# First cross-attention: exponentials of 1024 columns, first scores in three single banks, one output bank

## The edit

The second scores of two key-value heads go into a pair of banks and one exponential covers their 1024 columns; there are two such pairs (4 banks, before 2 single ones). The first scores get three single banks with a reduction of 512 columns for each head (before two pairs of banks with a reduction of 1024 each), and the output of pv gets one bank (before two). The second scores use 99 rows and no longer 128, so the rows behind are not cleared by GpSimd at the layer's beginning; and the split of the first tile's queries moves from GpSimd, behind the keys' preparation, to VectorE, ahead of it. The later tiles' split stays on GpSimd. The helper `qsplit` holds the same operations as the lines it replaces.

```diff
-    PT = [k.alloc([4, 4, P]) for _ in range(8)]
+    PT = k.alloc([8, 4, 512])
-    S1, S2, OB = k.banks(0, 2, 2), k.banks(4, 2), k.banks(6, 2)
+    S1, S2, OB = k.banks(0, 3), k.banks(3, 2, 2), k.banks(7, 1)
...
     def order():
+        yield "qsplit", 0, 0
         for t4 in range(4):
             yield "prep", 0, t4
             yield "prep2", 0, t4
-        yield "qsplit", 0, 0
         yield "qt", 0, 0
...
-                yield "second", i, 2 * j
-                yield "second", i, 2 * j + 1
+                yield "second", i, j
...
+    def qsplit(unit, by, i):
+        part = [qv[:, :, r, :] for r in range(6)]
+        sc, res = (a.rearrange("p (h d) -> p h d", d=16) for a in (qsc, qres))
+        by.wait_ge(pool if i > 1 else dve, "qparts", i - 1)
+        unit.tensor_scalar(qsc, k.X[:, i, :], 0.25, 1.0, ALU.mult, ALU.mult).then_inc(*by.done("qsc", i))
...
+        unit.tensor_copy(part[5], res).then_inc(*by.done("qparts", i))
...
             elif what == "first":
-                s1 = S1.take("s1", i, j, by=((dve, "mx", i, j),))
...
-                for u in range(2):
-                    h = 2 * j + u
-                    t = k.mm(s1[:, u, :], QS[i % 3][0:96, h, :], KS[b % 2][0:96, h // 4, :], True, True)
-                t.then_inc(*pe.done("s1", i, j))
+                for h in (2 * j, 2 * j + 1):
+                    s1 = S1.take("s1", i, h, by=((dve, "mx", i, h),))
+                    k.mm(s1, QS[i % 3][0:96, h, :], KS[b % 2][0:96, h // 4, :], True, True).then_inc(*pe.done("s1", i, h))
...
             elif what == "second":
-                v, t4 = tile(j)
                 bb = S2.take("s2", i, j, by=((act, "p", i, j),))
                 pe.wait_ge(dma, "mrow", i)
-                k.mm(bb, KS[b % 2][:, v, t4 * P:t4 * P + P], QS[i % 3][:, 4 * v:4 * v + 4, :].rearrange("p h n -> p (h n)"), True,
-                     True).then_inc(*pe.done("s2", i, j))
+                v, t4 = tile(2 * j)
+                for u in range(2):
+                    t = k.mm(bb[:, u, :], KS[b % 2][0:99, v + u, t4 * P:t4 * P + P],
+                             QS[i % 3][0:99, 4 * (v + u):4 * (v + u) + 4, :].rearrange("p h n -> p (h n)"), True, True)
+                t.then_inc(*pe.done("s2", i, j))
...
     def scalar():
...
-                    act.wait_ge(pe, "pv", i - 1, j // 4)
-                nc.scalar.activation(PT[v][:, t4].rearrange("p h n -> p (h n)"), S2.of("s2", i, j), ACT.Exp).then_inc(
-                    *act.done("p", i, j))
+                    act.wait_ge(pe, "pv", i - 1, j // 2)
+                nc.scalar.activation(PT[:, v:v + 2, t4, :], S2.of("s2", i, j), ACT.Exp).then_inc(*act.done("p", i, j))
...
     def vector():
+            if what == "qsplit" and i == 0:
+                qsplit(nc.vector, dve, 0)
...
             elif what == "first":
-                dve.wait_ge(pe, "s1", i, j)
-                nc.vector.tensor_reduce(MX[:, i % 2, 2 * j:2 * j + 2], S1.of("s1", i, j), AX.X, ALU.max, negate=True).then_inc(
-                    *dve.done("mx", i, j))
+                for h in (2 * j, 2 * j + 1):
+                    dve.wait_ge(pe, "s1", i, h)
+                    nc.vector.tensor_reduce(MX[:, i % 2, h:h + 1], S1.of("s1", i, h), AX.X, ALU.max, negate=True).then_inc(
+                        *dve.done("mx", i, h))
...
     def gpsimd():
+        nc.gpsimd.memset(kst[:, :, 96:128], 1.0).then_inc(*pool.done("kst0"))
         for buf in VA:
             nc.gpsimd.memset(buf[:, :, :, 16:32], 1.0).then_inc(*pool.done("ones"))
-        nc.gpsimd.memset(kst[:, :, 96:128], 0.0).then_inc(*pool.done("kst00"))
-        pool.wait_ge(pool, "kst00")
-        nc.gpsimd.memset(kst[:, :, 96:99], 1.0).then_inc(*pool.done("kst0"))
-        pool.wait_ge(pool, "kst0")
-        for buf in QS:
-            nc.gpsimd.memset(buf[96:128, :, :], 0.0).then_inc(*pool.done("qs0"))
-        pool.wait_ge(pool, "qs0")
...
-            elif what == "qsplit":
...
+            elif what == "qsplit" and i:
+                qsplit(nc.gpsimd, pool, i)
```

More of the change, by code:

```diff
@@ L757, in loads @@
             dma.start(sp, CX[:, 4 * b:4 * b + 4, :], ins["ctx_512"][b].rearrange("(t p) d -> p t d", p=P), "ctx", b)
-        sp.wait_ge(pool, "qs0")
         for i in range(NT):
@@ L762, in loads @@
             dma.start(sp, QS[i % 3][96:99, :, :], MT[i % 2][0:96, :], "mrow", i)
+    def qsplit(unit, by, i):
[3 more added lines that the diff above has]
+        unit.tensor_scalar(qsc, k.X[:, i, :], 0.25, 1.0, ALU.mult, ALU.mult).then_inc(*by.done("qsc", i))
+        by.wait_ge(by, "qsc", i)
+        by.wait_ge(pe, "qt", i - 1, 3) if i else None
+        unit.tensor_copy(part[0], sc).then_inc(*by.done("qhi", i))
+        by.wait_ge(by, "qhi", i)
+        unit.tensor_tensor(res, sc, part[0], ALU.subtract).then_inc(*by.done("qr1", i))
+        unit.tensor_copy(part[1], part[0]).then_inc(*by.done())
+        unit.tensor_copy(part[4], part[0]).then_inc(*by.done())
+        by.wait_ge(by, "qr1", i)
+        unit.tensor_copy(part[2], res).then_inc(*by.done("qmid", i))
+        by.wait_ge(by, "qmid", i)
+        unit.tensor_tensor(res, res, part[2], ALU.subtract).then_inc(*by.done("qr2", i))
+        unit.tensor_copy(part[3], part[2]).then_inc(*by.done())
+        by.wait_ge(by, "qr2", i)
+        unit.tensor_copy(part[5], res).then_inc(*by.done("qparts", i))
     def tensor():
@@ L767, in tensor @@
             if what == "prep2":
-                bb = S1.take("kt", i, j, by=((act, "ks", i, j),))[:, 0, :].bitcast(BF16).rearrange("p (h n) -> p h n", n=P)
+                bb = S1.take("kt", i, j, by=((act, "ks", i, j),)).bitcast(BF16).rearrange("p (h n) -> p h n", n=P)
                 pe.wait_ge(pool, "kparts", i, j)
@@ L773, in tensor @@
             elif what == "qt":
-                s1 = S1.take("qt", i, j, by=((act, "q", i, 2 * j + 1),))
-                pe.wait_ge(pool, "qparts", i)
+                pe.wait_ge(pool if i else dve, "qparts", i)
                 for u in range(2):
-                    bb = s1[:, u, :].bitcast(BF16).rearrange("p (h n) -> p h n", n=P)
+                    bb = S1.take("qt", i, j, u, by=((act, "q", i, 2 * j + u),)).bitcast(BF16).rearrange("p (h n) -> p h n", n=P)
                     for h in range(8):
@@ L781, in tensor @@
             elif what == "first":
-                s1 = S1.take("s1", i, j, by=((dve, "mx", i, j),))
                 pe.wait_ge(act, "q", i, 3)
                 pe.wait_ge(act, "ks", b, 3)
-                for u in range(2):
-                    h = 2 * j + u
-                    t = k.mm(s1[:, u, :], QS[i % 3][0:96, h, :], KS[b % 2][0:96, h // 4, :], True, True)
-                t.then_inc(*pe.done("s1", i, j))
+                for h in (2 * j, 2 * j + 1):
+                    s1 = S1.take("s1", i, h, by=((dve, "mx", i, h),))
+                    k.mm(s1, QS[i % 3][0:96, h, :], KS[b % 2][0:96, h // 4, :], True, True).then_inc(*pe.done("s1", i, h))
             elif what == "maxrows":
-                bb = S1.take("mr", i, by=((dve, "mr", i),))[:, 0, 0:64].bitcast(BF16)
+                bb = S1.take("mr", i, by=((dve, "mr", i),))[:, 0:64].bitcast(BF16)
                 pe.wait_ge(dve, "ms", i)
@@ L802, in tensor @@
                     ob = OB.take("o", i, j, by=((act, "ot", i, j),))
-                pe.wait_ge(act, "p", i, 16 * j + 4 * t4 + 3)
+                pe.wait_ge(act, "p", i, 8 * j + 2 * t4 + 1)
                 pe.wait_ge(pool, "ones")
@@ L806, in tensor @@
                 for v in range(4):
-                    p = PT[4 * j + v]
-                    t = k.mm(ob[32 * v:32 * v + 32, :], VA[b % 2][:, t4, 4 * j + v, :], p[:, t4].rearrange("p h n -> p (h n)"),
-                             t4 == 0, t4 == 3)
+                    t = k.mm(ob[32 * v:32 * v + 32, :], VA[b % 2][:, t4, 4 * j + v, :], PT[:, 4 * j + v, t4, :], t4 == 0, t4 == 3)
                 t.then_inc(*pe.done("pv", i, 4 * j + t4))
             elif what == "back":
-                bb = quad(S1.take("ott", i, j, by=((dve, "oa", i, j),))[:, 0, :])
+                bb = quad(S1.take("ott", i, j, by=((dve, "oa", i, j),)))
                 pe.wait_ge(act, "ot", i, j)
@@ L823, in scalar @@
                     act.wait_ge(pe, "pv", 4 * (i - 2) + 3, 7)
-                bb = S1.of("kt", i, j)[:, 0, :].bitcast(BF16).rearrange("p (h n) -> p h n", n=P)
+                bb = S1.of("kt", i, j).bitcast(BF16).rearrange("p (h n) -> p h n", n=P)
                 act.wait_ge(pool, "kst0")
@@ L827, in scalar @@
             elif what == "qt":
-                s1 = S1.of("qt", i, j)
                 for u in range(2):
@@ L832, in scalar @@
                         act.wait_ge(pe, "pv", i - 3, 7)
-                    bb = s1[:, u, :].bitcast(BF16).rearrange("p (h n) -> p h n", n=P)
+                    bb = S1.of("qt", i, j, u).bitcast(BF16).rearrange("p (h n) -> p h n", n=P)
                     nc.scalar.activation(QS[i % 3][0:96, 16 * j + 8 * u:16 * j + 8 * u + 8, :], bb[0:96], ACT.Copy).then_inc(
@@ L852, in vector @@
         for what, i, j in order():
```

(17 more changed lines are left out.)

## The computation

```python
def _L0_xattn_ref(q, k, v):
    NUM_Q_HEADS, NUM_KV_HEADS = 32, 8
    H, KV = NUM_Q_HEADS, NUM_KV_HEADS
    B, S, E = q.shape
    D, G = E // H, H // KV
    scale = math.sqrt(D)
    qh = q.reshape(B, S, KV, G, D).transpose(0, 2, 3, 1, 4)
    kh = k.reshape(B, S, KV, D).transpose(0, 2, 1, 3)
    vh = v.reshape(B, S, KV, D).transpose(0, 2, 1, 3)
    scores = jnp.einsum('bkgsd,bktd->bkgst', qh, kh) / scale
    weights = jax.nn.softmax(scores, axis=-1)
    out = jnp.einsum('bkgst,bktd->bkgsd', weights, vh)
    return out.transpose(0, 3, 1, 2, 4).reshape(B, S, E)
...
x = _layernorm(x + _L0_xattn_ref(x, ctx_512, ctx_512), axis=-1)
```

## The kernel as it stood

| what | value |
| --- | --- |
| time, median of 3 runs | 4991.47 us (4989.89 to 4992.49) |
| the profiled execution: its own time, its span | 4987.68 us, 4986.4 us |
| TensorE clock granted, mean of the span | 0.931 |
| first reductions (256), first and last start | 458.4 to 970.4 us |
| stretch 588 to 716 us of this layer: PE busy | 112.05 of 128 us |
| the same stretch: DVE busy | 95.99 us |
| the same stretch: ACT busy | 88.60 us |
| the same stretch: POOL busy | 33.05 us |
| the same stretch: granted TensorE clock | 0.99 |

### Its profile

The page is one execution under the profiler, slowest core; times in us unless marked ns, Lnnn a source line. Parts: engine busy times, 40 slices in busy tenths (PEclk is TensorE's granted clock), DMA queues, the critical chain, the costliest instruction groups (busy, mean ns, idle before and its releaser), DMA issues. The chain is left out here.

```text
span 4986.4 us, 64287 instructions
## 1 busy us (share of the span) xinstructions
PE 4345.5 (87%) x21143; PEld 2298.4 (46%) x21208; DVE 2952.2 (59%) x6491; ACT 1974.4 (40%) x4363; POOL 1699.2 (34%) x1862
## 2 busy tenths in 40 slices
PE   7996888899999858787799989759999998898688
PEld 6773222244445534454333333335555554343466
DVE  5875777668876987787256656633333332556622
ACT  1112666622112323666466676512212211455432
POOL 1324222101113864455011114455555554212411
PEclk9997999999999568899899999879999999899899
DMA  4330000020000001100012210039999887200000
GB/s 141 96 99 19 2 1 2 2 91 0 0 1 0 0 10 52 66 1 1 28 36 59 67 40 23 27 99 227 234 236 239 212 210 151 98 1 18 3 15 19
DMA packets 154393, 327.32 MB, mean 66 GB/s; under 512 B 25969, under 2 KB 39793, under 8 KB 152498
## 3 DMA queue, kind: packets, MB, share of 16 engines
q1 hardware_dynamic: 106370, 222.24, 13.6%
q0 software_dynamic: 46976, 100.56, 10.2%
q10 hardware_dynamic: 720, 0.40, 0.0%
HBM read 377.65 MB, written 79.30 MB: 92 GB/s over the span
## 5 line engine op out<-in xcount | busy, mean ns | idle before, releaser
L205 PE MATMUL ps<-arena 128*128 128x512 f32 (+15 forms) x16887 | 3791.0, 462 | 346.5 <-ACT arena L1786 54.0
L205 PEld LDWEIGHTS ps<-arena 128*128 128x128 f32 (+6 forms) x16952 | 1775.4, 170 | 2152.3 <-issue 1113.8
L210 PE MATMUL ps<-arena 128*128 128x128 f32 (+2 forms) x3232 | 425.1, 271 | 256.3 <-DVE arena L266 60.0
L210 PEld LDWEIGHTS ps<-arena 128*128 128x128 f32 (+2 forms) x3232 | 344.8, 140 | 448.4 <-issue 211.4
L2934 POOL DMA_INDIRECT moe_y<-arena x191 | 305.3, 1598 | 305.9 <-DVE arena L2903 236.7
L256 POOL TENSOR_SCALAR arena<-arena 128x1 f32<-128x1 f32 x160 | 51.7, 323 | 1035.8 <-DVE arena L250 958.0
L2474 DVE CUSTOM_DVE_ANT_0 arena<-ps,arena 128x384 f32<-128x384 f32 (+3 forms) x512 | 220.6, 487 | 283.2 <-PE ps L205 283.1
L867 DVE TENSOR_REDUCE arena<-ps 128x2 f32<-128x1024 f32 x256 | 303.7, 1218 | 86.1 <-PE ps L205 85.3
L2886 DVE SCALAR_TENSOR_TENSOR arena<-ps,arena 128x128 f32<-128x128 f32 x382 | 103.6, 313 | 409.6 <-ACT arena L2873 407.8
L2440 ACT ACTIVATE arena<-arena 128x384 f32<-128x384 f32 (+3 forms) x512 | 280.9, 550 | 163.4 <-DVE arena L2474 163.4
L2873 ACT ACTIVATE arena<-ps 128x192 f32<-128x192 f32 x191 | 63.1, 330 | 689.1 <-PE ps L205 689.1
(11 more groups left out here) (318 smaller groups left out, 4128.8 us busy)
## 6 DMA issues: line engine op xcount, KB each, us to landing
arena<-in_L_ffn_gu SPq DMA_DIRECT2D x191, 768.0 KB
arena<-in_L_ffn_dn SPq DMA_DIRECT2D x191, 256.0 KB
arena<-in_L_ffn_dn SPq DMA_DIRECT2D x191, 128.0 KB
arena<-in_L_ffn_w SPq DMA_DIRECT2D x64, 256.0 KB
moe_y<-arena SPq DMA_DIRECT2D x34, 256.0 KB
arena<-in_L_ffn_w_gate SPq DMA_DIRECT2D x32, 256.0 KB
arena<-in_L_ffn_w_up SPq DMA_DIRECT2D x32, 256.0 KB
arena<-in_L_ffn_w_down SPq DMA_DIRECT2D x32, 256.0 KB
```

What stands on the lines that cost most here:

```text
L205: return self.nc.tensor.matmul(out, lhsT, rhs, start=start, stop=stop, skip_group_check=True)
L210: return self.nc.tensor.transpose(out, in_, ident[0:n, 0:n])
```

## A guess before measuring

No engine was taken as full; TensorE, running in order, stood waiting on exponentials and reductions. Loop 52, last steps 6 and opening 11 us sum to 69 us saved, so 4922 us, range 4884 to 4960.

## Measured

About level: a run takes 0.26% less time than it did.

| what | before | after |
| --- | --- | --- |
| time, median of 12 runs | 4991.52 us (4989.89 to 4997.19) | 4979.57 us (4977.78 to 4981.08) |
| ratio, 95% interval | 1 | 0.9974 (0.9965 to 0.9983) |
| the profiled execution's span | 4986.4 us | 4978.8 us |
| first reductions, first and last start | 458.4 to 970.4 us | 446.1 to 961.9 us |
| the layer's last VectorE instruction starts | 1008.3 us | 997.7 us |

The kernel is 0.26% faster, 12 us, where 69 us were forecast. The first reduction starts 12.3 us earlier, and the layer ends 10.6 us earlier: the whole gain is there before the first score is reduced. Between the starts of the first and the last reduction the kernel before takes 512.0 us, the one after 515.8 us; a tile takes 33.2 us before and 33.4 after (mean of tiles 2 to 14, by the starts of their first reductions).

The account below looks back on a forecast made before the run.

Parts of the forecast that it names:

- the loop: The 236 steps behind the opening twenty, 14.75 tiles: 3.5 us saved of each tile's 33, together 52 us.
- The opening: Before the loop: GpSimd's clearing of 10.57 us goes and its query split leaves the path, 11 us saved.
- The step that failed: In the loop, two pairs of banks mostly remove TensorE's wait on the exponential, 0.38 us a step.
- VectorE's part: In the loop, split reductions cost about 1.5 us a tile, within slack; part of the freed time returns as reduction waits.
- The tail: The twenty last steps, without first scores, save 0.3 us each, some 6 us.
- The way to the slower side: Single-bank reductions and shorter lead make TensorE wait for VectorE each step: tile 35 us, about 5010 us; slower: 0.05.

## Looking back

### Why the prediction was wrong

The main cause: the loop kept its pace, 33.4 us a tile after and 33.2 before, because the change moved TensorE's waits and removed none: its weight loads waited 48.9 us in 128 for exponentials and reductions before, and 51.6 after. The 12 us that were measured are the layer's opening: with the new opening alone, and all banks as before, the kernel took 4973.7 us, 0.9972 of the time before, where the whole change stands at 0.9974. That the kernel is faster at all, as was forecast, rests on this opening and not on the loop, from which 52 of the 69 us were to come.

- **The opening was forecast at 11 us, and was right.** The first reduction started at 446.1 and no longer at 458.4 us. The casts beside GpSimd's clearing fell from as much as 3.17 us to 0.23, and the split of the first tile's queries went into the time in which the context is loaded.
- **The step that failed: that two pairs of banks would make the wait on the exponential "mostly go", 3.5 us of a tile's 33.** The loads of the second scores did stop waiting (2.4 us in 128, before 23.5), but TensorE runs in order, and the next thing in its order, pv (the matmuls that sum the values with the exponentials as weights), reads an exponential whose second scores were made only one step earlier. There it now waited 14.3 us. Even the fall from 23.5 to 16.7 us in all isn't the pairs' own: with the second scores alone put back to two single banks the loads waited 17.0 us for the exponential. A second buffer in front of ScalarE was of little use here while the reader behind ScalarE stood as close as before. Shown by a kernel in which pv alone was moved one step later: the wait on the exponential ahead of pv was gone, two steps of the tail took 1.96 us instead of 2.72, and the kernel took 4957.2 us, 0.9937 of the time before, some 18 us less than with the change as it was. With the old banks and the new opening the same move brought nothing (0.9977 against 0.9972).
- **VectorE's part was seen, but its waits were sized too small.** Two reductions of 0.65 us for one of 1217 ns were to cost about 1.5 us a tile (16 steps of 0.083 us are 1.3). Back to back they start 0.598 us apart, and the old ones 1.132, so the split costs 0.06 us a step, 1.0 us a tile: that was near. But waits on the reduction were to take back only "a part" of the freed time, and the loads' wait on reductions rose from 25.4 to 34.9 us in 128, more than the wait on the exponential fell. A kernel with the new opening, the three single banks and the one output bank, but the old second scores, took 4986.3 us, 12.5 more than the opening alone; that is what the first scores' and output's new arrangement costs, and the pairs, worth about 10 us, nearly pay for it. Whether the shorter ring, the split reductions or the one output bank costs most of the 12 us was not separated.
- **The wait was subtracted almost as if it stood alone.** Of the 6.1 us a tile that the loads waited for the exponential (0.38 us in each of 16 steps), 3.5 were counted as saved. With reductions over half the columns, which leaves half of the keys out of the maximum, the loads' wait on them (L205) fell from 29.0 to 13.1 us in 128 and the one on the exponential rose from 16.7 to 22.3; the kernel took 4935.9 us. With pv later alone the one on the exponential fell to 0.9 us and the one on the reductions rose to 35.0. Both together took 73 us off the changed kernel, the two alone 18 and 40. So a wait taken away is worth its row only if the other side can follow at once; here it couldn't.
- **The tail was forecast at 6 us and gave about 1.4** (from the last pair of reductions, at 970.40 and 961.29 us, to the end of the layer's last VectorE instruction 38.4 us before and 37.0 after). The same chain through pv held it: with pv one step later it took 31.9 us.
- **The way to the slower side**, a wait on VectorE in each step, existed, but with the one output bank it cost 12 us and not the 30 that were named.

### What to carry to other kernels

Follow a wait to its consumer before you count it as saved: when a buffer is added between two engines, ask what the in-order engine reads next, and move that reader as far back as the buffer now allows; otherwise the wait can just change its line, as here. Where one engine stops in turn for two others, the rows of the waits can't be subtracted one by one; test them singly and together, and don't expect the gains to add up. And when banks are taken from one stream for another, run the loss and the gain apart: here 12 and 10 us nearly cancelled, and the gain that was left came from elsewhere.

### What the runs showed of the hardware

Splitting a reduction out of PSUM costs VectorE little. Before, reductions of 1024 columns start 1.13 us apart where they stand back to back and TensorE is ahead of them: (3.48 - 1.22) / 2 in this row, 1.132 by the starts.

```profile
665.35 3.48 DVE L867 TENSOR_REDUCE arena<-ps 128x2 f32<-128x1024 f32 x3
```

After, reductions of 512 columns start (16.82 - 0.68) / 27 = 0.598 us apart, so the second instruction costs 2 x 0.598 - 1.132 = 0.06 us in sequence, although the listed durations (682 against 1217 ns) suggest 0.15. The opening alone would have said 0.02 (14 reductions in 16.48 us before, 28 in 16.82 after), but there the old reductions waited a little for TensorE at its lower clock (0.50 in 460 to 476 us). The Trainium skill's "Perfetto Trace Analysis", section "Optimizing Scalar/DVE Operations", gives some 125 ns of data access for each VectorE instruction on PSUM; in this pitch only 60 ns show, and the measurement decides.

A clearing on GpSimd stretches some of VectorE's instructions and leaves others alone. Before, beside three memsets that take 10.57 us together from 423.78 on, the three casts of 128 columns took 1.65 to 3.17 us (0.23 without), and the subtractions between them 0.29 us, the same as without:

```profile
425.72 1.65 DVE L680 CAST arena<-arena 128x128 bf16<-128x128 f32 x1 [3.53 <-DMA arena<-in_ctx]
427.40 0.29 DVE L682 TENSOR_TENSOR arena<-arena 128x128 f32<-128x128 f32 x1
...
430.93 0.29 DVE L686 TENSOR_TENSOR arena<-arena 128x128 f32<-128x128 f32 x1
431.26 3.17 DVE L688 CAST arena<-arena 128x128 bf16<-128x128 f32 x1
```

The memsets end at 427.29, 430.82 and 434.35 us, and the casts at 427.37, 430.90 and 434.43: each cast ends 0.08 us behind a memset, so here a cast waited out the whole memset beside it. The Trainium skill's "SBUF — State Buffer", section "SBUF: two separate sides", states an exclusive lock on a shared port, which VectorE's two-port modes need, and which an operation with two SBUF inputs contends for only against a GpSimd operation that reads SBUF; the trace agrees, 3.17 against 0.29 us, if the casts ran in such a mode, which no row shows.
